# AdaLN block with linear attention and a Hadamard feed-forward: the down weights' transform by TensorE products, and the first feed-forward layer norm inside the attention part

### What is the reference?

```python
mod = (silu(c) @ wmod).reshape(4, 6, 1, -1)
sa, ca, ga, sb, cb, gb = (mod[:, i] for i in range(6))
ga, gb = (sign(g) * max(abs(g), 0.25) for g in (ga, gb))   # sign(0) = 1
h = layernorm(x) * (1 + ca) + sa
r, k, v = sigmoid(h @ Wr.T), h @ Wk.T, h @ Wv.T
scale = exp(arange(T)[:, None] * log(sigmoid(decay)))
state = cumsum(k * v / clip(scale, 1e-10), axis=1) * scale
out = r * state
out = (out - mean(out, (1, 2))) * rsqrt(var(out, (1, 2)) + 1e-5) * gn_weight + gn_bias
x = x + ga * (out @ Wo.T)
h = layernorm(x) * (1 + cb) + sb
hidden = fwht(silu(h @ W1.T) * (h @ W3.T))
out = x + gb * (hidden @ W2.T)
```

### What was edited?

The butterflies and their GpSimd code are gone. The rows of the down weights are laid out so that a partition holds 16 consecutive rows; a 128 by 128 matrix (a 16 by 16 Hadamard matrix spread over the partitions) is multiplied with the slice in float32 after the third products of the tile (`mixing_slice`). ScalarE and VectorE turn the outcome into a pair of half-precision parts, which goes to a DRAM scratch and back in another order of rows, and the product with the Hadamard matrix is then two half-precision matmuls per bank in place of one in float32. The fourth slice's product moves from the second to the last tile of pass 4. The first two feed-forward tiles are loaded and normalised during the last two tiles of pass 3; the first one's transposes and modulation lie between passes 3 and 4, the second one's within the second tile of pass 4, and sums and splits are spread over pass 4.

```diff
         stage_t = place(102, [P, 2048])
+        stage_m = place(86, [P, HC, 2, P], F16)
...
+        xp = [xa, place(24, [P, TC, D])]
...
 
             return tile.rearrange("p (i l) t -> p l i t", l=2)
 
-        def ln2_source(kk, j):
-
-            return xh[j % 2], kk + 2 * (j // 2)
+        def ln2_source(st, kk, j):
+
+            return (xp if st == 0 else xh)[j % 2], kk + 2 * (j // 2)
+
+        bank_gap = (5, 6, 7, 4)
 
         def bank_chain(m):
 
...
 
+        w2_mid = nc.dram_tensor("w2_mid", [H, 2 * P], F16).ap()
...
-        w2_cols = w2t.rearrange("(j p) (g d) -> g p j d", p=P, d=P)
+        w2_cols = w2t.rearrange("(p s) (g d) -> g p s d", p=P, d=P)
...
                         sp.dma_start(xa, x_tiles[n + 2]).then_inc(xa_in, 16)
+                    if last and t >= TPB - 2:
+
+                        if t == TPB - 2:
+                            sp.wait_ge(t1_ready, KC * NT)
+                        else:
+                            sp.wait_ge(r_ready, KC * (NT - 1))
+                        i = t - (TPB - 2)
+                        sp.dma_start(xp[i].rearrange("p a b -> p (a b)"), x1_dram[i]).then_inc(xh_in[i], 16)
                     if prep == "max":
...
+                    if prep == "w2":
+
+                        sp.wait_ge(mid_hi, 4 * (t + 1))
+                        sp.wait_ge(mid_lo, 4 * (t + 1))
+                        sp.dma_start(w2_mid.rearrange("(p s) e -> p (s e)", p=P),
+                                     stage_m.rearrange("p s l d -> p (s l d)")).then_inc(mid_out, 16)
+                        sp.wait_ge(mid_out, 16 * (t + 1))
+                        sp.dma_start(stage_m.rearrange("p g l d -> p g (l d)"), w2_mid.rearrange("(g p) e -> p g e", p=P)
+                                     ).then_inc(mid_in, 16)
                     if prep == "w2" and t > 0:
                         store_w2(t - 1)
-                    if last and t == TPB - 1:
-
-                        sp.wait_ge(out_done, KC * NT)
-                        for i in range(2):
-                            sp.dma_start(xh[i].rearrange("p a b -> p (a b)"), x1_dram[i]).then_inc(xh_in[i], 16)
+                    if prep == "none" and t == 2:
                         sp.wait_ge(prep_out, 16 * 3 * TPB)
+                        sp.wait_ge(t2_ready, 2 * KC)
                         for m in range(3):
...
                 pool.wait_ge(h2_sum, 4 * done + 3)
                 nc.gpsimd.tensor_tensor(t4, b21, t2, ALU.subtract).then_inc(h2_sum, 1)
 
-            def butterflies(t, i):
-
-
-                if i > 0:
-                    pool.wait_ge(butterfly, 8 * t + 2 * i)
-                else:
-                    pool.wait_ge(prep2_in, 16 * (t + 1))
-                    waits(pool, prep2_lo, 3 * t)
-                src, dst = (stage_a, stage_b) if i % 2 == 0 else (stage_b, stage_a)
-                src = src.rearrange("p (a two h) -> p a two h", two=2, h=P << i)
-                dst = dst.rearrange("p (a two h) -> p a two h", two=2, h=P << i)
-                nc.gpsimd.tensor_tensor(dst[:, :, 0, :], src[:, :, 0, :], src[:, :, 1, :], ALU.add
-                                        ).then_inc(butterfly, 1)
-                nc.gpsimd.tensor_tensor(dst[:, :, 1, :], src[:, :, 0, :], src[:, :, 1, :], ALU.subtract
...
-                                butterflies(t, c - 1)
+                            if last and t == TPB - 1 and c == 1:
+                                power2(1)
                         if not (last and t >= TPB - 2):
                             power1(n + 2)
-                        if t == TPB - 1:
-                            if prep == "w2":
-                                butterflies(t, 2)
+                        if last and t == TPB - 2:
+                            power2(0)
                     if prep == "w13":
                         combine_w13(n)
                     if last and t == TPB - 1:
                         batch_coefficients(b)
-                        butterflies(t, 3)
-                    if not qkv and t < 2:
-                        power2(t)
-                    if not qkv and t >= 2:
-                        combine_h(0, t - 2)
+                    if prep == "none" and t == 0:
+                        combine_h(0, 0)
                     if wo:
                         for c in range(TC):
 
...
-                    if prep == "w2" and t < TPB - 1:
-                        butterflies(t, 3)
+                    if prep == "none" and t == 1:
+                        combine_h(0, 1)
                     if prep == "none" and t == TPB - 1:
...
 
-            def split_w2(t):
-
+            def split_w2(t, first=0):
+
+                if t == 0:
+                    act.wait_ge(prep_lo, 2 * 3 * TPB)
+                else:
+                    act.wait_ge(comb2, 4 * t)
+                    act.wait_ge(prep2_lo, 3 * t - 1)
                 for i in range(4):
                     act.wait_ge(had_ready, 4 * t + i + 1)
-                    copy(stage_b[:, T * i:T * (i + 1)], ps[i][:, :], w2_scale).then_inc(had_read, 1)
+                    copy(stage_b[:, T * i:T * (i + 1)], ps[first + i][:, :], float(H) ** -0.5).then_inc(had_read, 1)
                 act.wait_ge(had_read, 4 * t + 4)
 
                 if t == 0:
@@ -823,6 +837,13 @@
                 copy(halves[:, 0, 0], row_blocks(stage_b, 0)[:, :, 0:64]).then_inc(prep2_hi, 1)
                 copy(halves[:, 0, 1:3], row_blocks(stage_b, 1).rearrange("p q (h w) -> p h q w", h=2)
                      ).then_inc(prep2_hi, 1)
+
+            def high_mixed(t):
+
+                for i in range(4):
+                    act.wait_ge(mix_ready, 4 * t + i + 1)
+                    copy(stage_m[:, 4 * i:4 * i + 4, 0, :], ps[i].rearrange("p (s d) -> p s d", d=P),
+                         scale[:, S_W2:S_W2 + 1]).then_inc(mid_hi, 1)
 
...
+                        if t == 0:
+                            high_h_blocks(0, 0)
                         if t == 1:
-                            split_w2(TPB - 1)
+                            act.wait_ge(t2_ready, 2 * KC)
+                            high_h_sums(0, 0)
+                            for j in range(KC):
+                                modulate2(0, 1, j, j)
                         if t == 2:
-                            for j in range(KC):
-                                modulate2(0, 0, j, 4 + j)
+                            high_h_blocks(0, 1)
                         if t == TPB - 1:
-                            high_h(0, 0)
-                            for j in range(KC):
-                                modulate2(0, 1, j, 4 + j)
-                            high_h(0, 1)
+                            split_w2(TPB - 1, TC)
+                            high_h_sums(0, 1)
                         continue
...
                             weight_high(3)
+                        if c == 2 and prep == "w2":
...
                             normalise_batch(b, t, n)
+                    if last and t == TPB - 1:
+                        act.wait_ge(state_done, KC * NT)
+                        act.wait_ge(out_done, KC * NT)
+                        for j in range(KC):
+                            modulate2(0, 0, j, bank_gap[j])
...
 
+            def low_mixed(t):
+
+                for i in range(4):
+                    dve.wait_ge(mid_hi, 4 * t + i + 1)
+                    nc.vector.scalar_tensor_tensor(
+                        out=stage_m[:, 4 * i:4 * i + 4, 1, :], in0=ps[i].rearrange("p (s d) -> p s d", d=P),
+                        scalar=col(scale, S_W2), in1=stage_m[:, 4 * i:4 * i + 4, 0, :], op0=ALU.mult,
+                        op1=ALU.subtract).then_inc(mid_lo, 1)
+
...
-                    if prep == "none" and t < 2:
-                        layer_norm2(0, t)
...
                                     ffn_scales()
+                            if prep == "w2" and c == 2:
...
                             if wo and t == 0 and c == 2:
                                 split_n(n, t)
+                            if last and t == TPB - 1 and c == 1:
+                                statistics2(0, 1)
+                            if last and t == TPB - 1 and c == 2:
+                                normalise2(0, 1)
...
                             normalise(xa, xa, ln_done)
+                        if last and t == TPB - 2:
+                            normalise2(0, 0)
                     if last and t == TPB - 1:
                         batch_spread(b, 4)
                         batch_variance(b, 4)
                         split_n(n + 1, 0)
-                    if prep == "none" and t == TPB - 1:
-                        low_h(0, 0)
                     if wo:
...
 
-            def hadamard_slice(t):
-
-                pe.wait_ge(had_in, 16)
-                pe.wait_ge(butterfly, 8 * (t + 1))
+            def mixing_slice(t):
+
+                pe.wait_ge(mix_in, 16)
+                pe.wait_ge(prep2_in, 16 * (t + 1))
                 for i in range(4):
```

(129 more changed lines are left out.)

### What does the profiler show before the change?

How to read it: one execution, slowest core, us unless ns; L and a number is a source line. 1 busy time by engine, 2 the same in 40 slices (tenths; PEclk the granted TensorE clock), 3 DMA queues, 4 the chain that set the end, 5 groups by cost and what they waited for, 6 DMA issues and landing times.

```text
span 2690.2 us, 37296 instructions
## 1 busy us (share of the span) xinstructions
PE 2543.8 (95%) x14448; PEld 1429.0 (53%) x14448; DVE 1809.7 (67%) x2200; ACT 1111.8 (41%) x1602; POOL 1094.6 (41%) x740
## 2 busy tenths in 40 slices
PE   6999999997887999999999999999999999999998
PEld 2344444443333465664646656466564655647556
DVE  7787787886656667575666756657666675766655
ACT  3235435534325435434443533534344353354432
POOL 0124454557786434333523523342352343334323
PEclk8999999998899999999999999999999999999999
DMA  7233233242333532532432352253234235324321
GB/s 267 102 134 106 90 141 130 90 169 76 100 106 151 214 109 96 190 109 86 155 142 101 105 186 97 98 196 113 82 127 170 96 106 188 110 95 160 107 89 67
DMA packets 99716, 340.21 MB, mean 126 GB/s; under 512 B 6996, under 2 KB 22612, under 8 KB 92248
## 3 DMA queue, kind: packets, MB, share of 16 engines
q1 hardware_dynamic: 99544, 337.84, 35.6%
HBM read 282.21 MB, written 55.60 MB: 126 GB/s over the span
## 4 chain that ended last, share of the span: by engine, by line
PE 64%; POOL 6%; DVE 3%; DMA 3%; issue 3%; ACT 1%; POOLq 0%; DVEq 0%; ACTq 0%
PE bank L1653 12%; PE bank L1657 12%; PE bank L1655 12%; PE bank L1727 7%; PE bank L1730 7%; PE bank L1729 7%; DMA arena<-w_scratch 3%; PE bank L1481 1%; POOL arena L679 1%; POOL arena L628 1%; DVE arena L1053 1%; PE bank L1475 1%; PE bank L1473 1%; PE bank L1474 1%; PE bank L1517 1%
## 5 line engine op out<-in xcount | busy, mean ns | idle before, releaser
L1653 PE MATMUL bank<-arena 128*128 128x512 f16 x1792 | 681.6, 380 | 32.3 <-DMA arena<-w_scratch 13.4
L1657 PE MATMUL bank<-arena 128*128 128x512 f16 x1792 | 681.5, 380 | 0.0
L1655 PE MATMUL bank<-arena 128*128 128x512 f16 x1792 | 681.0, 380 | 0.0
L742 ACT ACTIVATE arena<-bank 128x512 f32<-128x512 f32 (+1 forms) x486 | 289.2, 597 | 891.9 <-PE bank L1657 719.9
L1730 PE MATMUL bank<-arena 128*128 128x256 f16 x1792 | 488.5, 273 | 0.0
L1729 PE MATMUL bank<-arena 128*128 128x256 f16 x1792 | 488.5, 273 | 0.0
L1727 PE MATMUL bank<-arena 128*128 128x256 f16 x1792 | 488.5, 273 | 0.0
L742 ACT ACTIVATE arena<-arena 128x512 f16<-128x512 f32 (+4 forms) x392 | 356.5, 950 | 149.8 <-POOL arena L713 59.1
L708 POOL TENSOR_TENSOR arena<-arena 128x512 f32<-128x512 f32 x64 | 95.1, 1486 | 656.5 <-DVE arena L1376 457.0
L1473 PE MATMUL bank<-arena 128*128 128x512 f16 x768 | 297.7, 388 | 43.9 <-DVE arena L1275 25.3
L1653 PEld LDWEIGHTS bank<-arena 128*128 128x128 f16 x1792 | 175.8, 98 | 241.5 <-DMA arena<-w_scratch 16.4
(11 more groups left out here) (152 smaller groups left out, 3779.0 us busy)
## 6 DMA issues: line engine op xcount, KB each, us to landing
arena<-w_scratch SPq DMA_DIRECT2D x128, 896.0 KB, 4.5
arena<-w_scratch SPq DMA_DIRECT2D x112, 512.0 KB, 3.3
arena<-x SPq DMA_DIRECT2D x32, 1024.0 KB, 5.3
arena<-x_scratch SPq DMA_DIRECT2D x32, 1024.0 KB, 7.0
x_scratch<-arena SPq DMA_DIRECT2D x16, 1024.0 KB, 3.9
out<-arena SPq DMA_DIRECT2D x16, 1024.0 KB, 5.4
w_scratch<-arena SPq DMA_DIRECT2D x8, 1792.0 KB, 7.0
arena<-w SPq DMA_DIRECT2D x8, 1024.0 KB, 7.9
```

Of the source, the lines that this page charges most:

```text
L742: return nc.scalar.activation(dst, src, ACT.Copy, scale=scale)
L1653: nc.tensor.matmul(psum[:, :], buf[:, kk, 2 * w, :], hop[:, h, 2 * kk, :], start=(first and kk == 0), stop=False, skip_group_check=True)
L1655: nc.tensor.matmul(psum[:, :], buf[:, kk, 2 * w, :], hop[:, h, 2 * kk + 1, :], start=False, stop=False, skip_group_check=True)
L1657: end = nc.tensor.matmul(psum[:, :], buf[:, kk, 2 * w + 1, :], hop[:, h, 2 * kk, :], start=False, stop=(last and kk == 1), skip_group_chec ...
```

### How long did it take before?

| What | Value |
|---|---|
| median of three runs (lowest, highest) | 2691.97 us (2691.47, 2692.84) |
| the profiled execution's own time | 2691.96 us |
| its span | 2690.2 us |
| TensorE matmul busy | 2543.8 us, 95% |
| VectorE, ScalarE, GpSimd busy | 67%, 41%, 41% |
| TensorE matmul busy from 600 to 800 us, granted clock | 166.75 of 200 us, 0.91 |
| TensorE matmul busy from 800 to 1000 us, granted clock | 177.54 of 200 us, 0.96 |
| 1 MB from SBUF to a DRAM scratch, issue to landing | 3.9 us |
| 1 MB from a DRAM scratch to SBUF, issue to landing | 7.0 us |

### What was expected?

The prediction took in-order TensorE, busiest in passes 3 and 4 but waiting for other engines, as the bound. Savings of 33.3, 5 and 8 us, 46 in all, less 7 and 5 gave 34 us: 2658 us, between 2642 and 2675 us.

### Faster or slower?

The edit saved 1.5% of the run time.

The changed kernel takes 2650.21 us (2649.61 to 2650.61 in four runs) against 2691.88 us: 41.7 us less, a ratio of 0.9845 with a 95% interval of 0.9827 to 0.9862. The profiled execution took 2650.61 us, its span is 2648.8 us.

A forecast was written before the change was run, and what follows sets the result against it.

The forecast's parts named there:

- the wait for the last butterfly: Pass 3, before the Hadamard product: TensorE waits three times for GpSimd's last butterfly; removing the butterflies saves 33.3 us.
- The float32 product: Mixing product on TensorE: replaces the float32 Hadamard product, eight records in 6.04 us, at the same price or a little less.
- 7 us for the half-precision products: Added Hadamard product on TensorE: eight half-precision matmuls at 0.22 us for each of four slices, costing 7 us.
- The 5 us for the butterflies between passes 3 and 4: Last two butterflies, ahead of GpSimd's additions between the passes: taking them off TensorE's chain saves say 5 us.
- the 8 us forecast: Before the first hidden product: moving layer norm and splits earlier removes say 8 of TensorE's 10.2 us wait.
- 5 us for such waits: Allowance of 5 us for new waits, from VectorE and ScalarE converting four banks per tile and pass 4's new order.
- The way through DRAM: Between mixing and Hadamard products: 3.9 and 7.0 us plus casts and issue, hidden, though closely, behind about 26 us of matmuls.
- VectorE's conversions: Counter-case: these or the DRAM trip hold TensorE some 12 us longer per slice, about 2705 us; slower by over 0.2%: 0.04.
- forecast of 34 us: Whole kernel: net gain, 46 us saved less 7 us of added products and 5 us of new waits.

### Why was the prediction right, and where it was off?

**The main cause is the wait for the last butterfly, as forecast.** Before, TensorE stood 33.3 us in pass 3, the pass that transforms the down weights, behind GpSimd's butterflies, three times. With the butterflies alone cut down to a few columns the kernel took 2652.24 us against 2692.50; with the new transform alone it took 2655.41 us; with the layer norm's move alone 2694.25 us, no measurable difference. The changed kernel, 2650.21 us, has no wait of TensorE left in pass 3, which fell from 207.9 to 174.5 us.

**The butterflies cost in a second way, which the prediction did not see.** It treated them as a dependency alone. With butterflies of the old size left on GpSimd beside the new transform, on data that nobody waits for, the kernel took 2665.51 us, and pass 3 took 190.9 us, about halfway back: GpSimd's load makes VectorE late, by longer instructions and by results that VectorE waits for (12.5 us against 3.6 in the changed kernel, 615 to 765 us). How much of the 33.3 us was due to that load isn't shown, as no run kept the dependency without it. The scan's median was 3045 ns before, 2181 ns in that run and 1285 ns in the changed kernel, while the product that reads one input from PSUM stayed at 740 to 751 ns in all three. The Trainium skill, "SBUF — State Buffer", section "Who interferes with whom", says that a VectorE instruction with two SBUF inputs contends with a GpSimd instruction that reads SBUF, and one with at most one SBUF input, outside the two-port modes, does not; these rows agree.

**The float32 product was priced too high.** The prediction let the new float32 product (the mixing product) cost what the float32 Hadamard product had cost or a little less, and counted 7 us for the half-precision products that come on top. The old product took 6.0 to 6.7 us after each of the three waits; the new one has no wait ahead of it and takes 3.43 us. Around the first of the old ones, from 640 to 652 us, the granted clock was 0.57 of 2.4 GHz, between the levels of 1.2 and 2.4 GHz, after TensorE had stood for 13.8 us; in the changed kernel it is 1.00 there. That is 8 to 9 us for three slices, which the sum lacked. The products added cost about what was said: with the transform alone, pass 3 was 7.9 us longer than with butterflies cut down, which had made it 41.3 us shorter. So pass 3 gave 41.3 - 7.9 = 33.4 us.

**The 5 us for the butterflies between passes 3 and 4 were wrong.** The prediction took the last two butterflies, which stood there ahead of GpSimd's additions, for part of a chain on which TensorE depends. With these made small, pass 4 took 72.9 us against 73.0. TensorE waited there, 5.3 us, for VectorE's splits of the group-normed tile; GpSimd's additions, which the butterflies held up, were not what it waited for.

**The wait of 10.2 us at the end of pass 4, before the first hidden product, fell to 2.3 us, the 8 us forecast, but part of it was spent again.** Pass 4 gained 4.8 us in all: TensorE stands still there for 16.0 us, where it was 21.3 us, and is busy for 0.5 us more, at a granted clock of 0.87 against 0.91. The 4.8 us come from the layer norm's move alone: pass 4 takes 72.9 us without the move and 68.2 to 68.6 us with it, under either transform. The new order uses PSUM banks 4 to 7 for transposes between the passes, so that the first output product of pass 4 needs banks that the tile before still holds. VectorE's timeline in the changed kernel:

```profile
780.47 0.69 DVE L1083 TENSOR_TENSOR arena<-arena 128x512 f16<-128x512 f32 x1 [0.72 <-ACT arena L865]
781.08 1.40 DVE L1408 SCALAR_TENSOR_TENSOR arena<-bank,arena 128x512 f32<-128x512 f32 x2
```

The evictions (L1408) stand behind the four splits (L1083), and TensorE goes on at 781.97 us after a wait of 8.9 us, where it had waited 5.3 us for the splits alone. Another 4.2 us stand at the third tile of pass 4. The prediction had allowed 5 us for such waits.

**The way through DRAM, which the prediction expected to be hidden, but closely, had room**: 14 us in the first slice and some 10 us in the next two. VectorE's conversions held TensorE up nowhere in pass 3 either, where it has no wait left.

**Some 3 us lie after pass 4 and were not forecast.** The hidden and down products run 3.1 us shorter; with the transform alone 3.3 us and with the transform beside butterflies that nobody waits for 5.4 us, but with the butterflies cut down or the norm's move alone not at all (0.4 and 0.1 us longer). So it goes with the new transform. In the changed kernel the waits for weight loads went from 13.4 to 12.3 us, and the same 10976 matmuls kept TensorE busy for 2.0 us less. The granted clock accounts for most of that. Beyond the first few us of the stretch, where it is low in both kernels, it fell twice before: it was 0.68 from 1355 to 1360 us and 0.66 from 1810 to 1815 us, each time around the end of a wait of 3.2 or 3.3 us for weights; in the changed kernel it fell once (0.66 from 2220 to 2225 us). Why the weights come sooner stays open.

Against the forecast of 34 us, the float32 products brought 8 to 9 us more and the stretch after pass 4 some 3 us more, and the butterflies between the passes 5 us less. Measured are 33.4 + 4.8 + 3.1 us and 0.1 us ahead of pass 3, together 41.4 us of span.

### What carries over to other kernels?

When TensorE waits for a long chain on another engine, price three things: the wait, the slower clock of the products right after it, and what the chain's load does to a third engine. Here turning the butterflies on GpSimd into one more product on TensorE and a way through DRAM cost 8 us in pass 3 and saved 41. Moving work ahead of a wait pays only if the engine it moves to has room there: the same move of the layer norm cost 5.3 us in pass 3 while the butterflies were there, and nothing once they had gone.

### What did the runs show of the hardware?

- VectorE's scan of 128 by 512 elements took 1.23 to 1.28 us in pass 3 where GpSimd was idle. Where it began in the middle of a GpSimd instruction on a whole tile, it ended about 1.1 us after that instruction: it took up to 3.26 us beside the butterflies before, and 4.97 us beside a subtraction of 4.51 us in the run with additions that nobody waited for.
- A slice of 1 MB went to DRAM in 3.9 us and came back in rows of 0.5 KB in 6.2 us, beside a busy TensorE.
